# Two plain graph sums and the first transformer projection in one stage, with node operations in blocks of tiles, and the transformer sums zeroed after the first gathers are started

## The chip, the cores and the metric

The kernel runs on one core of a Trainium2 chip. The metric is device time in microseconds (us). The kernel before takes 5744.9 us, the median of three runs (5737.29 to 5744.96). The engines are TensorE (PE; its weight loads are listed as PEld), VectorE (DVE), ScalarE (ACT), GpSimd (POOL) and SyncE (SP, which issues most transfers; POOL issues the indirect ones).

## The reference

A graph of 3125 nodes with 128 features, 100000 edges sorted by target. Four layers follow one another, each on the normalised and rectified state of the node:

```python
h = max(layernorm(x), 0); x = x + L0(h)      # relations, attention, 32 edge types
h = max(layernorm(x), 0); x = x + L1(h)      # plain sum 1
h = max(layernorm(x), 0); x = x + L2(h)      # plain sum 2
h = max(layernorm(x), 0); x = x + L3(h)      # two transformer convolutions

L1: h * in_root, summed over the edges of each target (and the node itself), * out_root
L2: h * root2, summed over the edges of each target, * root2
L3: h = relu(h @ W_in + b_in); per layer l:
    q, k, v, skip = h @ [Wq, Wk, Wv, Wskip] + biases
    attention over the edges with softmax per target, gate against skip,
    batch norm over all nodes, relu, + h
```

The roots are powers of -1/2 of node degrees: `in_degree + 1`, `hist + 1` and `max(hist, 1)`.

## The kernel before, in words

The nodes lie in 25 tiles (NT) of 128 rows; `X`, `H` and `acc` hold all of them in SBUF, 25 x 128 elements in each of 128 partitions. Everything is float32.

Work is written in blocks (`nc.Block()`). Each engine has its own instruction list in a block, and all engines meet at its end, so nothing of a later block starts while a transfer or an engine of an earlier one is waited for. `by_vector` is a block with VectorE alone; `inverse_root` is one where ScalarE takes the square root and VectorE does a Newton step. Inside a block the order of an engine is the order of its list, and engines meet through semaphores. `link` makes VectorE wait for its own instruction before the next.

`pair_counts` (L856) makes, from the edges, the matrix of edge counts between every pair of node tiles, 625 matrices of 128 x 128, in HBM (`pair_matrices`). `pair_sums` (L966) then forms the plain sum of one layer: for each target tile 25 matrices are fetched by one transfer (1600 KB, a ring of three), 25 matmuls add into one bank of PSUM (eight banks in turn, `tile_sums`), and VectorE copies the bank to `acc` (L1000). The sum of a layer needs all 25 tiles of its input rows, so `pair_sums` is called twice, with node operations between.

The node operations go over all 25 tiles with one instruction each (128 x 3200): after the first sum `H + acc`, times a root, added to `X`, then `norm_relu` (L1166 to L1182), `inverse_root` for the next root, and the scaling of `H` (L853). After the second sum come `run_flags` (L1592, flags of the edge layout, independent of the sums), the residual, `norm_relu`, the turning of the rows by TensorE (`turn_nodes`, L1205, and ScalarE's copies L1212), the product with `W_in` (`project`, L1270 and L1281), the rectification, and `transformer_layer`: turning again, the product with the four 128 x 128 matrices in one (128 x 512), the storing of keys and values to HBM (`kv_conv`, L1228) and the edge term (L2552, L2553).

`conv_pass` (L1626) begins with a block in which VectorE zeroes two arrays of sums (`acc` and `more_sums`, L1711) and sets two small things. The next block is the pass itself: POOL gathers rows of `kv_conv` for 202 groups of four steps (808 indirect transfers, `gather_rows`, L1356) into four slots, VectorE forms scores from them, TensorE turns one-hot matrices and multiplies, and 25 groups later the weighted rows are added to the sums. The pass comes once in each of the two transformer layers.

## Time and profile before

| | us |
|---|---|
| median of three runs | 5744.9 |
| the profiled execution, time | 5756.4 |
| its span, first to last instruction | 5754.6 |
| PE busy | 3297.5 (57%) |
| DVE busy | 4012.6 (70%) |
| ACT busy | 2059.1 (36%) |
| POOL busy | 2483.0 (43%) |

The page gives the busy tenths of each engine in 40 slices of 144 us, with the clock granted to TensorE and the traffic:

```profile
PE   0783555555514843444669456666664466676763
DVE  5774777777558777777321567887887568778786
POOL 0003777777710000000000277777770477777760
PEclk6895666666657986777889667777776567778776
GB/s 104 267 381 156 149 149 149 149 151 147 154 62 87 187 100 134 148 147 147 219 192 242 80 180 199 200 200 200 201 197 47 105 190 200 203 196 203 197 181 41
```

How to read it: the stretch from slice 20 to slice 22 (2818 to 3254 us of the span) holds the two plain sums and what follows them up to the first gather of the first transformer layer. The two stretches of POOL at 7 behind it are the gathers of the two transformer passes. In rows of the timeline the columns are the start, the time, the engine, the line, the operation with output and input, the count, and in brackets the idle time before it with what ended it. The suffix "q" of an engine is its sequencer. In rows by stretches the columns are the stretch, its length, the busy time of each engine with the number of its instructions, the share of full speed that was granted to TensorE (1.00 is 2.4 GHz, 0.50 is 1.2 GHz), the share of the transfer engines and the traffic. A float32 matmul has two records.

### The profile page before, as it was taken

How to read it: one execution, taken by the hardware profiler on the slowest of the kernel's cores; microseconds unless marked ns; L12 is line 12 of the kernel's file. 1: busy time of each engine (PE TensorE's matmuls, PEld its weight loads, DVE VectorE, ACT ScalarE, POOL GpSimd, SP SyncE). 2: the span in 40 equal slices, each digit the busy share in tenths (PEclk: the TensorE clock that was granted, in tenths of full speed). 3: DMA queues.
4: the chain of work that ended last, by engine and by line, in shares of the span. 5: the costliest groups of instructions: out<-in, count | busy, mean ns of one | idle time of the engine just before them, and what ended most of it. 6: DMA issues, size and time to landing. Idle time of an engine off the chain costs nothing. (4 is left out here: it accounts for less than half of the span.)

```text
span 5754.6 us, 81933 instructions
## 1 busy us (share of the span) xinstructions
PE 3297.5 (57%) x19921; PEld 2749.0 (48%) x19952; DVE 4012.6 (70%) x11837; ACT 2059.1 (36%) x4997; POOL 2483.0 (43%) x2471
## 2 busy tenths in 40 slices
PE   0783555555514843444669456666664466676763
PEld 0332545554513642333569356655663355565652
DVE  5774777777558777777321567887887568778786
ACT  0673444444410002222100035555553034555552
POOL 0003777777710000000000277777770477777760
PEclk6895666666657986777889667777776567778776
DMA  3694555555523633333556266666661366666661
GB/s 104 267 381 156 149 149 149 149 151 147 154 62 87 187 100 134 148 147 147 219 192 242 80 180 199 200 200 200 201 197 47 105 190 200 203 196 203 197 181 41
DMA packets 607849, 955.07 MB, mean 166 GB/s; under 512 B 66136, under 2 KB 403464, under 8 KB 589786
## 3 DMA queue, kind: packets, MB, share of 16 engines
q1 hardware_dynamic: 484338, 625.01, 32.5%
q0 software_dynamic: 118064, 322.86, 20.1%
q8 instruction: 175, 2.87, 0.2%
q10 hardware_dynamic: 5048, 2.49, 0.2%
q14 instruction: 224, 1.84, 0.1%
HBM read 576.77 MB, written 373.33 MB: 165 GB/s over the span
## 5 line engine op out<-in xcount | busy, mean ns | idle before, releaser
L1356 POOL DMA_INDIRECT k_rows<-kv_conv,src_i x1616 | 1625.9, 1006 | 2315.5 <-DVEq L1872 1823.8
L1356 POOL DMA_INDIRECT k_rows<-fused_table,pidx_i x808 | 822.3, 1018 | 283.5 <-issue 170.6
L1903 PE MATMUL pQX<-QX,onehotT 128*128 x3232 | 671.9, 372 | 431.9 <-DVE weight_terms L1769 331.3
L1903 PEld LDWEIGHTS pQX<-QX,onehotT 128*128 128x128 f32 x3232 | 583.3, 267 | 495.2 <-issue 494.4
L1918 PE MATMUL pA<-summands,onehot_sum 128*128 128x136 f32 x3040 | 612.0, 362 | 269.1 <-DVE more_sums L1805 243.4
L1528 PE MATMUL pQX<-QX,onehotT 128*128 x1616 | 447.8, 448 | 464.2 <-DVE rule_scores L1493 449.6
L1968 ACT ACTIVATE away<-iota,dloc 128x128 f32<-128x128 f32 x1616 | 516.0, 390 | 542.7 <-PE pA L1918 534.9
L1918 PEld LDWEIGHTS pA<-summands,onehot_sum 128*128 128x128 f32 x3040 | 533.6, 256 | 326.3 <-issue 180.2
L1768 DVE TENSOR_TENSOR products<-k_rows,pQX 128x512 f32<-128x512 f32 x404 | 275.1, 681 | 494.7 <-DMA k_rows<-kv_conv,src_i 492.9
L1528 PEld LDWEIGHTS pQX<-QX,onehotT 128*128 128x128 f32 x1616 | 372.6, 289 | 486.7 <-issue 486.7
L902 DVE TENSOR_SCALAR onehot_src<-iota_half,bucket_local 128x128 bf16<-128x128 bf16 x1408 | 347.2, 247 | 163.2 <-PE counts_ps L928 157.3
L1991 ACT CAST onehotT<-pT 128x512 f32<-128x512 bf16 x404 | 236.2, 585 | 551.6 <-PE pT L1895 549.8
L920 PE MATMUL counts_ps<-zero_half 128*128 128x512 bf16 x322 | 127.6, 535 | 416.5 <-issue 297.6
L903 DVE TENSOR_SCALAR onehot_dst<-iota_half,bucket_local 128x128 bf16<-128x128 bf16 x1408 | 346.8, 246 | 0.0
L941 ACT COPY counts<-counts_ps 128x512 f32<-128x512 f32 x352 | 180.7, 600 | 461.5 <-PE counts_ps L928 461.5
L1488 DVE TENSOR_TENSOR products<-k_rows,pQX 128x512 f32<-128x512 f32 x202 | 138.7, 686 | 262.1 <-DMA k_rows<-fused_table,pidx_i 247.8
L992 PE MATMUL tile_sums<-H,pair_counts 128*128 128x128 f32 x2500 | 283.8, 278 | 61.3 <-DMA pair_counts<-pair_matrices 61.3
L992 PEld LDWEIGHTS tile_sums<-H,pair_counts 128*128 128x128 f32 x2500 | 283.4, 194 | 61.7 <-DMA pair_counts<-pair_matrices 61.7
L1972 ACT ACTIVATE onehot_sum<-away,ones 128x512 f32<-128x512 f32 x404 | 291.7, 722 | 13.1
L1569 ACT CAST onehotT<-pT 128x512 f32<-128x512 bf16 x202 | 118.3, 585 | 478.8 <-PE pT L1519 477.4
L1759 DVE TENSOR_TENSOR onehot<-iota,dloc 128x512 bf16<-128x512 f32 x408 | 279.0, 684 | 1.2 <-PEq L1706 1.2
L1772 DVE TENSOR_REDUCE sums<-products 128x16 f32<-128x512 f32 x404 | 277.0, 686 | 0.0
(481 smaller groups left out, 6337.1 us busy)
## 6 DMA issues: line engine op xcount, KB each, us to landing
second_halves<-k_rows SPq DMA_DIRECT2D x606, 256.0 KB, 3.0
v_rows_back<-second_halves SPq DMA_DIRECT2D x404, 256.0 KB, 4.1
fused_table<-fused_rows SPq DMA_DIRECT2D x200, 512.0 KB, 5.1
pair_matrices<-counts SPq DMA_DIRECT2D x88, 1024.0 KB, 3.8
pair_counts<-pair_matrices SPq DMA_DIRECT2D x50, 1600.0 KB, 6.3
rows<-second_halves SPq DMA_DIRECT2D x202, 256.0 KB, 2.9
k_rows<-kv_conv,src_i POOLq DMA_INDIRECT x1616
k_rows<-fused_table,pidx_i POOLq DMA_INDIRECT x808
```

The costliest lines, as they stand in the source:

```text
L902: dve.tensor_scalar(OHS[:, b, e, :], iota[:, :], local[:, 1, col], None, ALU.is_equal)
L903: ins = dve.tensor_scalar(OHD[:, b, e, :], iota[:, :], local[:, 0, col], None, ALU.is_equal)
L992: ins = pe.matmul(pS[:, t % 8, 0:D], A[:, t % RING, u, :], rows[:, u, :], start=u == 0, stop=u == NT - 1)
L1356: pool.indirect_dma_start(out=slots[:, g, e, :], out_offset=None, in_=table, in_offset=bass.IndirectOffsetOnAxis(ap=indices[:, k:k + 1], a ...
L1528: ins = pe.matmul(pQX[:, e, 0:D + XC], OT[:, b, e, :], net.QX[:, bass.ds(t, 1), 0:D + XC], start=True, stop=True)
L1759: dve.tensor_tensor(OH[:, (n - 1) % NG, :, :], wide(net.iota[:, :], 1, GS), wide(net.dloc[:, cols], 2, P), ALU.is_equal).then_inc(onehot_r ...
L1768: made = own(dve.tensor_tensor(PR[:, :, :], K[:, g, :, 0:D], pQX[:, :, 0:D], ALU.mult))
L1772: made = own(dve.tensor_reduce(R1[:, :, :], PR[:, :, :].rearrange("p e (h c) -> p e h c", h=H), AX, ALU.add))
L1903: ins = pe.matmul(pQX[:, e, 0:D + H], OT[:, (n - 1) % 2, e, :], net.QX[:, bass.ds(t, 1), 0:D + H], start=True, stop=True)
L1918: ins = pe.matmul(products_of(m, e), OS[:, b, e, :], M[:, b, e, :], start=True, stop=True)
L1968: ins = act.activation(away[:, e, :], net.iota[:, :], ACT.Abs, scale=-1.0, bias=net.dloc[:, col:col + 1])
L1972: act.activation(OS[:, b, :, :], away[:, :, :], ACT.Relu, scale=-1.0, bias=net.ones[:, 0:1]).then_inc(sum_onehot.sem, 1)
```

## The change

- `pair_sums` is gone. A new function `plain_layers` holds, in a single block, both sums, all node operations between and behind them, the products with `W_in` and with the four matrices of the first transformer layer, the storing of keys and values, and the edge term.
- Its node operations work on seven blocks of 4, 4, 4, 4, 4, 3 and 2 tiles (`node_blocks`), each in the list of VectorE as soon as the last tile of the block is summed. In the second sum the products of a block stand in TensorE's list a number of tiles late: turning 1, `W_in` 2, turning again 4, the 512-wide product 5; VectorE's parts 0, 3 and 6.
- The sums use two banks of PSUM instead of eight. The 50 fetches are one list; the seven stores of keys and values stand behind all of them in SP's list.
- All degree roots are made at once before `pair_counts` (a `[P, 3, NT]` array), and `run_flags` is called there too.
- In `conv_pass` the block that zeroes is gone. Its instructions stand in VectorE's list of the pass, behind the first two one-hots and ahead of the first scores. This holds for both transformer layers.
- `transformer_layer` turns, projects and makes the edge term itself only in the second layer.

```diff
-def pair_sums(net, rows):
+def node_blocks(net):
+    NT = net.NT
+    cuts = list(range(0, NT - 4, 4)) + [NT - 2, NT]
+    return [(b, cuts[b], cuts[b + 1]) for b in range(len(cuts) - 1)]
+
+def plain_layers(net, roots, XR, kv_table):
...
+    def ending(k, late):
+        return [blk for blk in blocks if blk[2] - 1 == k - late]
...
             def _(sp):
-                for t in range(NT):
+                for t in range(2 * NT):
                     if t >= RING:
                         sp.wait_ge(summed.sem, summed.after(t - RING + 1))
...
+                for b, a, z in blocks:
+                    sp.wait_ge(placed.sem, placed.after(z))
+                    sp.dma_start(tiles[:, a:z, :], KV[:, a:z, :]).then_inc(kept.sem, 16)
+                sp.wait_ge(kept.sem, kept.after(16 * NB))
             def _(pe):
+                def tile_sum(t, rows):
                     pe.wait_ge(fetched[t % RING].sem, fetched[t % RING].after(16 * (t // RING) + 16))
-                    if t >= 8:
-                        pe.wait_ge(taken.sem, taken.after(t - 7))
+                    if t >= 2:
+                        pe.wait_ge(taken.sem, taken.after(t - 1))
                     for u in range(NT):
+                        if t == NT:
+                            for b, a, z in blocks:
+                                if u == a:
+                                    pe.wait_ge(light.sem, light.after(b + 1))
...
+                for t in range(NT):
+                    tile_sum(t, H)
+                for k in range(NT + 6):
+                    if k < NT:
+                        tile_sum(NT + k, L)
+                    for b, a, z in ending(k, 1):
+                        pe.wait_ge(made.sem, made.after(b + 1))
+                        turn("rows", b, lambda j: M[:, b % 2, j, :], z - a)
+                    for b, a, z in ending(k, 2):
+                        pe.wait_ge(copied.sem, copied.after(turns["rows", b]))
...
+                    for b, a, z in ending(k, 4):
+                        pe.wait_ge(mapped.sem, mapped.after(b + 1))
+                        turn("h", b, lambda j: H[:, a + j, :], z - a)
+                    for b, a, z in ending(k, 5):
+                        pe.wait_ge(copied.sem, copied.after(turns["h", b]))
+                        if b:
+                            pe.wait_ge(placed.sem, placed.after(a))
...
             def _(dve):
+                def normed(n, a, z, to, scale=None):
+                    tmp = acc[:, a:z, 0:D]
+                    centre_rows(dve, link, X[:, a:z, :], to, tmp, st[:, :, a:z])
+                    dve.sem_inc(centred.sem, 1)
+                    dve.wait_ge(rooted.sem, rooted.after(n + 1))
...
                 for t in range(NT):
                     dve.wait_ge(summed.sem, summed.after(t + 1))
-                    dve.tensor_copy(net.acc[:, t, 0:D], pS[:, t % 8, 0:D]).then_inc(taken.sem, 1)
+                    dve.tensor_tensor(acc[:, t, 0:D], pS[:, t % 2, 0:D], H[:, t, :], ALU.add).then_inc(taken.sem, 1)
...
+                    for b, a, z in blocks:
+                        if t == z - 1:
+                            normed(b, a, z, L[:, a:z, :], roots[:, 2, a:z]).then_inc(light.sem, 1)
...
-        with nc.Block() as block:
-            @block.vector
-            def _(dve):
-                link = net.dve.on(dve)
-                for a in acc:
-                    dve.memset(a[:, :, :], 0.0)
-                dve.tensor_copy(half[:, :], net.ident[:, :])
-                link(dve.memset(state[:, :], -BIG))
...
                 dve.sem_inc(taken.sem, NG)
+                link(dve.tensor_copy(half[:, :], net.ident[:, :]))
                 onehot(1)
                 onehot(2)
+                for a in acc:
+                    dve.memset(a[:, :, :], 0.0)
+                link(dve.memset(state[:, :], -BIG))
...
+        net.row_flags = sb("row_flags", [net.HEADS, 2, net.NB * BATCH])
+        run_flags(net)
         pair_counts(net)
-        pair_sums(net, net.H)
...
+        plain_layers(net, roots, XR, kv_conv)
```

How TensorE's list changes. Before, from the end of `pair_counts` (`counts_ps`) on; a branch is the beginning or the end of a block, and each of the two sums is 625 matmuls:

```order
7499 L895 UNCONDITIONAL_BRANCH
7500 L985 UNCONDITIONAL_BRANCH
7501 L992 MATMUL tile_sums<-H,pair_counts 128x128 x625
7502 L976 UNCONDITIONAL_BRANCH
7503 L985 UNCONDITIONAL_BRANCH
7504 L992 MATMUL tile_sums<-H,pair_counts 128x128 x625
7505 L976 UNCONDITIONAL_BRANCH
7506 L1613 UNCONDITIONAL_BRANCH
7507 L1619 MATMUL run_flags_turned<-ident,run_flags_wide 4x64 x26
7508 L1600 UNCONDITIONAL_BRANCH
7509 L1199 UNCONDITIONAL_BRANCH
7510 L1205 MATMUL turned<-ident,node_tmp 128x128 x25
```

In the changed kernel, from the same place on (`light_rows` is the scaled input of the second sum, `block_rows` the normalised block behind it):

```order
7504 L1041 MATMUL tile_sums<-H,pair_counts 128x128 x625
7505 L1041 MATMUL tile_sums<-light_rows,pair_counts 128x128 x125
7506 L1049 MATMUL block_turned<-ident,block_rows 128x128 x4
7507 L1041 MATMUL tile_sums<-light_rows,pair_counts 128x128 x25
7508 L1065 MATMUL block_h<-weight_mats,block_rows_turned 128x128 x4
7509 L1041 MATMUL tile_sums<-light_rows,pair_counts 128x128 x50
7510 L1049 MATMUL block_turned<-ident,H 128x128 x4
7511 L1041 MATMUL tile_sums<-light_rows,pair_counts 128x128 x25
7512 L1049 MATMUL block_turned<-ident,block_rows 128x128 x4
7513 L1076 MATMUL projected<-weight_mats,block_h_turned 128x512 x4
```

There is no branch between the sums any more, and the turning and the products stand between tiles of the second sum. The end of the same list, from the last tile's 25 matmuls (row 7540) on:

```order
7540 L1041 MATMUL tile_sums<-light_rows,pair_counts 128x128 x25
7541 L1065 MATMUL block_h<-weight_mats,block_rows_turned 128x128 x3
7542 L1076 MATMUL projected<-weight_mats,block_h_turned 128x512 x4
7543 L1049 MATMUL block_turned<-ident,block_rows 128x128 x2
7544 L1065 MATMUL block_h<-weight_mats,block_rows_turned 128x128 x2
7545 L1049 MATMUL block_turned<-ident,H 128x128 x3
7546 L1076 MATMUL projected<-weight_mats,block_h_turned 128x512 x3
7547 L1049 MATMUL block_turned<-ident,H 128x128 x2
7548 L1076 MATMUL projected<-weight_mats,block_h_turned 128x512 x2
```

Behind the last tile 9 of the 25 512-wide products, 5 `W_in` products and 7 turnings are left. VectorE's list at the start of the transformer pass, before (the first row is the edge term):

```order
5860 L2553 TENSOR_REDUCE QX<-kv_nodes 128x25x4
5861 L2071 UNCONDITIONAL_BRANCH
5862 L1707 UNCONDITIONAL_BRANCH
5863 L1711 MEMSET acc 128x3400
5864 L1711 MEMSET more_sums 128x3400
5865 L1712 CAST ident_half<-ident 128x128
5866 L1713 MEMSET run_state 4x1
5867 L1706 UNCONDITIONAL_BRANCH
5868 L1743 UNCONDITIONAL_BRANCH
5869 L1759 TENSOR_TENSOR onehot<-iota,dloc 128x512 x2
5870 L1768 TENSOR_TENSOR products<-k_rows,pQX 128x512
```

And in the changed kernel:

```order
6046 L1156 TENSOR_REDUCE QX<-acc 128x2x4
6047 L1015 UNCONDITIONAL_BRANCH
6048 L1891 UNCONDITIONAL_BRANCH
6049 L2021 CAST ident_half<-ident 128x128
6050 L1907 TENSOR_TENSOR onehot<-iota,dloc 128x512 x2
6051 L2025 MEMSET acc 128x3400
6052 L2025 MEMSET more_sums 128x3400
6053 L2026 MEMSET run_state 4x1
6054 L1916 TENSOR_TENSOR products<-k_rows,pQX 128x512
```

The two large zeroings now stand behind the one-hots, in the block in which POOL gathers, and one end and beginning of a block is gone.

## Rows read from the trace of the kernel before

**Rows 1.** Busy time by stretches; the columns are named in the first line.

```profile
core 0: us, PE busy (x) PEld busy (x) DVE busy (x) ACT busy (x) POOL busy (x), PEclk, DMA share, GB/s
2824.00:2900.00 76.00, 76.00 (x683) 76.00 (x682) 4.07 (x14) 0.00 (x0) 0.00 (x0) 1.00 0.79 288
...
2960.00:3008.00 48.00, 0.00 (x0) 0.00 (x0) 35.28 (x28) 0.68 (x3) 0.00 (x0) 0.52 0.11 42
...
3150.50:3232.00 81.50, 40.31 (x174) 26.27 (x175) 58.96 (x139) 7.59 (x15) 0.00 (x0) 0.71 0.08 30
```

**Rows 2.** Timeline of the first sum: start, time, engine, line, operation, idle before.

```profile
2817.95 22.28 PE L992 MATMUL tile_sums<-H,pair_counts 128*128 128x128 f32 x181 [12.82 <-DMA pair_counts<-pair_matrices]
2825.64 0.29 DVE L1000 COPY acc<-tile_sums 128x128 f32<-128x128 f32 x1 [29.27 <-PE tile_sums L992]
...
2959.64 0.29 DVE L1000 COPY acc<-tile_sums 128x128 f32<-128x128 f32 x1 [5.29 <-PE tile_sums L992]
```

**Rows 3.** Timeline between the sums and at the end of the second.

```profile
3008.09 7.12 PE L992 MATMUL tile_sums<-H,pair_counts 128*128 128x128 f32 x41 [48.49 <-DMA pair_counts<-pair_matrices]
...
3150.25 0.29 DVE L1000 COPY acc<-tile_sums 128x128 f32<-128x128 f32 x1 [5.29 <-PE tile_sums L992]
...
3161.05 3.49 DVE L2503 TENSOR_TENSOR acc<-acc,degree_roots 128x3200 f32<-128x3200 f32 x1 [0.52 <-PEq L1600]
```

**Rows 4.** Timeline of the square root in a normalisation.

```profile
2988.48 0.18 DVE L1171 TENSOR_SCALAR stats<-stats 128x25 f32<-128x25 f32 x1
2989.15 0.23 ACT L1149 ACTIVATE stats<-stats 128x25 f32<-128x25 f32 x1 [27.77 <-PEq L2071]
2989.41 0.32 DVE L1155 RECIPROCAL stats<-stats 128x25 f32<-128x25 f32 x1 [0.75 <-ACT stats L1149]
```

**Rows 5.** Groups of instructions, costliest first: line, operation, count, busy us, mean ns.

```profile
L1768 DVE TENSOR_TENSOR products<-k_rows,pQX 128x512 f32<-128x512 f32 x404 | 275.1, 681 | 494.7 <-DMA k_rows<-kv_conv,src_i 492.9 <-PE pQX L1903 0.5
L1777 DVE TENSOR_TENSOR head_weights<-sums,weight_terms 128x16 f32<-128x16 f32 x404 | 68.1, 168 | 0.0
```

**Rows 6.** Timeline of turning and products behind the second sum.

```profile
3194.34 0.42 PEld L1205 LDWEIGHTS turned<-ident,node_tmp 128*128 128x128 f32 x4 [0.30 <-ACT hT L1212]
...
3196.10 5.82 PE L1270 MATMUL rows<-weight_mats,hT 128*128 128x128 f32 x50 [0.81 <-PEq L1198]
...
3211.55 21.70 PE L1270 MATMUL rows<-weight_mats,hT 128*128 128x512 f32 x50 [0.80 <-PEq L1198]
```

**Rows 7.** Timeline from the last store to the first score.

```profile
3234.19 0.36 SPq L1228 DMA_DIRECT2D kv_conv<-kv_nodes  x1
3237.92 3.49 DVE L2552 TENSOR_TENSOR kv_nodes<-QX,weight_rows 128x3200 f32<-128x3200 f32 x1 [3.76 <-PEq L1263]
3241.45 3.49 DVE L2553 TENSOR_REDUCE QX<-kv_nodes 128x100 f32<-128x3200 f32 x1
3246.21 2.89 DVE L1711 MEMSET acc<- 128x3400 f32 x1 [1.28 <-PEq L2071]
3249.76 2.89 DVE L1711 MEMSET more_sums<- 128x3400 f32 x1 [0.66 <-issue]
...
3254.16 1.30 POOL L1356 DMA_INDIRECT k_rows<-kv_conv,src_i  x1 [1613.66 <-DVEq L1872]
...
3261.09 0.69 DVE L1768 TENSOR_TENSOR products<-k_rows,pQX 128x512 f32<-128x512 f32 x1 [6.45 <-DMA k_rows<-kv_conv,src_i]
```

**Rows 8.** Timeline of the same place in the second transformer layer.

```profile
4512.16 3.49 DVE L2553 TENSOR_REDUCE QX<-kv_nodes 128x100 f32<-128x3200 f32 x1
...
4524.86 1.31 POOL L1356 DMA_INDIRECT k_rows<-kv_conv,src_i  x1 [210.16 <-DVEq L1872]
```

**Rows 9.** Busy time by stretches: a transformer pass, the relation sums, the second turning.

```profile
3500.00:3800.00 300.00, 207.84 (x1200) 184.87 (x1198) 242.98 (x709) 154.68 (x409) 230.84 (x228) 0.75 0.68 200
...
1850.00:2093.00 243.00, 199.96 (x1388) 167.96 (x1388) 190.39 (x684) 0.00 (x0) 0.00 (x0) 1.00 0.66 185
...
3204.00:3211.00 7.00, 5.83 (x25) 4.63 (x25) 0.40 (x1) 3.44 (x7) 0.00 (x0) 0.51 0.00 0
```

More of the change, by code:

```diff
@@ new lines, in _, with root, copy @@
+            @block.scalar
+            def _(act):
+                def root(n, a, z):
+                    act.wait_ge(centred.sem, centred.after(n + 1))
+                    act.sqrt(st[:, 0, a:z], st[:, 1, a:z]).then_inc(rooted.sem, 1)
+                def copy(what, b, to, n):
+                    act.wait_ge(turned.sem, turned.after(turns[what, b]))
+                    act.copy(to[:, 0:n * P], pT[:, 0:n * P]).then_inc(copied.sem, 1)
+                for b, a, z in blocks:
+                    root(b, a, z)
+                for k in range(NT + 6):
+                    for b, a, z in ending(k, 0):
+                        root(NB + b, a, z)
+                    for b, a, z in ending(k, 1):
+                        copy("rows", b, MT, z - a)
+                    for b, a, z in ending(k, 4):
+                        copy("h", b, HT, z - a)
```

177 lines of the change are left out of this document (118 added, 59 removed).

## The prediction

> **What bounds the kernel now.** I read the busy slices first, to find the place; then the busy time by stretches; then the timeline row by row from the first sum to the first score of the transformer pass. The slices show that no engine is full over the whole span, so shares over the span say nothing about this change. By stretches [rows 1] the place falls into three kinds. Inside a sum TensorE is busy 76.00 of 76.00 us at the full granted clock (1.00, which is 2.4 GHz), and the transfer engines have a share of 0.79: the sum is TensorE's. Between the sums, 48 us, TensorE has no instruction and VectorE works 35.28 us. Behind the second sum, 81.5 us, TensorE is busy for 40 and VectorE for 59, one after the other. So some 130 us hold only half a stream of work, and VectorE's part of it needs nothing that only the end of a sum gives, save for the last tiles.
>
> The clock of the stretch: the first sum starts at 2817.95 and its last bank is copied at 2959.64 + 0.29 [rows 2], 142.0 us; the second starts at 3008.09, its last copy ends at 3150.54, and the residual starts at 3161.05 [rows 3], so 48.2 us lie between the sums and 10.5 us of run flags behind them. The first gather is issued at 3254.16 [rows 7]. From the first matmul of the sums to that gather it is 436.2 us. That is what the change rewrites.
>
> **Part 1, the first sum: no change.** From the first to the last copy 24 tiles take 134.0 us, 5.58 us each [rows 2]; the first tile takes 7.7, 2.1 more. With two banks tile t+2 waits for the taking of tile t. VectorE's longest absence is a block's normalisation: five passes over 128x512 at 0.68 (a two-input row of that size, [rows 5]) with about 0.04 of hand-over are 3.6 us; eight small operations at 0.17 [rows 5] and the same hand-over 1.6; the square root trip, from 2988.66 to 2989.41 in [rows 4], 0.75. That is 5.9 us, with the taking and the update of X in front (0.29 each, [rows 2], and hand-over) 6.6. A bank has two tile times, 11.2 us. It isn't late. 142.0 us stay.
>
> **Part 2, the seam.** The last block (two tiles) has passes of about 0.42 (between 0.29 for 128 columns and 0.68 for 512): 2.3 + 1.6 + 0.75 + 0.65 = 5.3 us after the last tile. TensorE needs its rows only after 23 of 25 matmuls of the next tile, 5.1 us. 48.2 us become about 0.3. The fetch isn't late either: the 50 are one list with a ring of three. If everything hiding this failed, the end would be VectorE's 5.3 us in full; from below, nothing.
>
> **Part 3, the second sum.** 25 tiles at 5.58 are 139.6 us, without the slow first tile (142.45 before). TensorE's other work now stands in the same list and is not hidden by anything: it is the bound. Before the last tile's end, by the order, come 43 turnings at 0.105 at full clock (0.42 for four, [rows 6]), 4.5 us; 20 `W_in` products at 5.82/25 = 0.233, 4.7; 16 wide products at 21.70/25 = 0.868, 13.9 [rows 6]. Sum 23.1. Waits: a block's rows are ready 6.3 us after its last tile (5.7 without the scaling, and one taking), TensorE comes for them after 5.58 and the four turnings before, 6.0; that is 0.3 for each of six blocks, and once about 1 us for a copy by ScalarE where two turnings stand together. 3 us. VectorE's own work in four tile times (28 us) is 4 takings, 5.7, 1.1 for h, 3.5 for the projected rows and 1.5 for the edge term, 13 us: it keeps up. Part 3: 139.6 + 23.1 + 3 = 165.7.
>
> **Part 4, the tail.** After the last tile the last blocks go from engine to engine. I walk it: block 6 normalised at +5.1 us (TensorE meanwhile does three `W_in` products and four wide ones, until +4.2); h of block 5 at +6.0; the projected rows of block 4 are taken until +9.5 (0.86 a tile, as TensorE and VectorE went before in step, [rows 6]); its edge term +11.0; h of block 6 +11.7; block 5 projected by +12.1 and taken +14.3; its edge term +15.4; TensorE turns, ScalarE copies and TensorE projects block 6 until +15.9, taken +16.9. Then the last store: from its issue to the next block 3.7 us before (3234.19 to 3237.92, [rows 7]). 20.6 us. Ends: VectorE's work alone, 13 + 2 us of landing, 15 us; and with TensorE at half clock (7 turnings, 5 + 9 products, 9.6 us twice) and 0.2 us more for each of a dozen hand-overs, 33 us. I take 20.6, the walk with this trace's durations.
>
> **Part 5, to the first gather.** No edge term block, no zeroing block. In the second layer the reduction ends at 4515.65 and the gather starts at 4524.86 [rows 8], 9.2 us; Before, the gather came 1.4 us behind the second zeroing's end (3249.76 + 2.89, and 0.1 for the two small things, [rows 7]), one end of a block between them; the first zeroing itself stood 1.28 us behind a block end. What stays of the way is 1.4 to 2.2 us. I take 1.4 for the first layer (where the block end is in part 4) and 1.8 for the second: the second saves 7.4.
>
> Is the zeroing hidden? VectorE does 0.2 + 1.3 us of cast and one-hots and then two zeroings, 3.55 us from the first's start to the second's [rows 7], so up to 7.1. It is free again about 8.6 us after its start; the first group of rows lands 6.9 us after the first gather (3254.16 to 3261.09). So the first scores are up to about 1 us late. Nothing waits for them soon: POOL has four slots, 16 gathers at 300/228 = 1.3 us [rows 9], before it needs the first one back. POOL, with 230.84 busy of 300 and a gap behind each gather, sets the pace of the pass, so a pass that starts earlier ends earlier. Cost 0 us; between 0 and 7.1 for each pass.
>
> The page SBUF — State Buffer of the Trainium skill (section Who interferes with whom) says a VectorE instruction with at most one SBUF input outside the two-port modes does not contend with GpSimd, while two-port copies shut out its descriptor writing. The spacing of 3.55 us for 3400 elements is one element a cycle, which agrees with the zeroing being the harmless kind; no row has a zeroing beside a gather. Its trap applied to the zeroing would give the first rival.
>
> **Part 6, moved work.** The run flags cost 10.5 us as before [rows 3], now before the pair counts, alone again; about 1 more, since TensorE is not at full clock there. The roots in one array cost 0.7 there, and the two later ones are gone with the 48 us.
>
> **The sum.** 142.0 + 0.3 + 165.7 + 20.6 + 1.4 + 12.2 = 342.2 against 436.2: 94.0 saved. With 7.4 in the second layer 101.4. The span goes from 5754.6 to 5653, the profiled execution from 5756.4 to 5655. The median of the runs is 11.5 us under the profiled execution; 5744.9 - 101.4 = 5643.5. I forecast 5643.
>
> **Rivals.**
> 1. *The zeroing is not hidden under the gathers.* POOL's first issues are held, or the first scores come late and the slots with them. For it: no row shows the two side by side, and the first gather of each layer takes 1.31 us [rows 8]. Against: POOL needs no score for 16 gathers. Up to 7.1 us in each of two passes, 14 in all: 5657.
> 2. *VectorE's chain in blocks is much longer than its rows.* The node operations before were 25 tiles wide; now a block has 13 chained instructions with a fixed part each, and the change does not bring the overlap it is made of. At double the length, 11.8 us, banks come 1 us late at each of 14 blocks, TensorE waits 6 us for each of six blocks in the second sum, and the seam and tail grow by 5 each: 14 + 36 + 10 = 60 us of 101. Against: all its sizes lie between rows of this trace. 5703. At 1.3 times the length it is about 15 us, 5658.
> 3. *TensorE's clock falls.* The second sum is now cut by waits for VectorE and ScalarE. In the second turning the granted clock was 0.51 with TensorE's work in pieces behind a pause [rows 9]. If the whole second sum ran at 1.2 GHz, 139.6 + 23.1 would double: 163 us more, 62 us slower than before, 5806. It decides from 102/163, when over 63% of that stretch runs at the lower level. Against: the relation sums were busy for 200 of 243 us, with waits in each group, at 1.00 [rows 9]; pauses of 0.3 us are far shorter than the ones before the turning.
>
> On rival 3 the page TensorE: Matmul & The Clock Gate of the Trainium skill (section A second HAM failure mode: psum-queue depth-cycling) says that cycling through PSUM banks with small idles between groups can make the clock swing between its two levels. The change goes from eight banks to two and adds such waits, so the rule speaks against it; the relation sums and the wide products of this trace, which also cycle banks, don't show it.
>
> **How the numbers follow.** The forecast with its own spread (waits in part 3 between 0 and 10, the tail between 15 and 33, part 5 by 1, and 4 us between runs) 0.78: 5634 to 5661. Rival 1 in a measurable size 0.10, 5650 to 5657. Rival 2 0.09, 5658 to 5703. Rival 3 in full 0.02, in part 0.01. The range 5632 to 5664 leaves out most of rival 2 and all of rival 3, and the ends of the forecast's own spread. A measurement of this kernel can tell 0.2%, 11.5 us. Faster by more than that 0.97, within 0.01, slower 0.02.
>
> **What would show it.** Right: one row of TensorE from the first matmul of the sums with no pause over 1 us at the seam; 25 tiles of the second sum in 163 to 170 us at 1.00; the last key store issued 15 to 20 us after the last tile; the first gather 1.4 to 2.2 us behind the block end in both layers, with zeroings beside it and gathers 1.25 us apart; both passes as long as before. Wrong: TensorE idle by more than 1 us for `block_rows` or `acc`; a granted clock under 0.9 in the second sum; a gather over 2 us beside a zeroing; passes that grew by what the start gained.

## The result and the profile after

The changed kernel takes 5604.2 us, the median of four runs (5599.43 to 5609.24), against 5744.9 us (5737.29 to 5748.09, four runs) of the kernel before: ratio 0.9758, 95% interval 0.9746 to 0.9771. That is 140.7 us less. The forecast was 5643.5 us, 101.4 less, with a range of 5632 to 5664: the time lies below it. The direction and the forecast's steps at the sums held; 39 us came from a stage of which the change touches no line, only what stands ahead of it.

First the stretches of the changed kernel that answer to [rows 1, 9]: first sum, second sum, tail to the first gather, a stretch of the transformer pass.

```profile
2784.00:2926.00 142.00, 142.00 (x1249) 142.00 (x1249) 43.12 (x126) 1.23 (x6) 0.00 (x0) 0.98 0.80 298
2926.00:3090.20 164.20, 163.26 (x1370) 155.14 (x1368) 62.50 (x177) 7.33 (x18) 0.00 (x0) 1.00 0.67 243
3090.20:3109.30 19.10, 10.59 (x36) 4.91 (x34) 16.01 (x52) 1.43 (x4) 0.02 (x1) 1.00 0.18 62
3500.00:3800.00 300.00, 207.20 (x1185) 183.13 (x1185) 235.93 (x693) 153.30 (x404) 230.85 (x227) 0.74 0.69 200
```

TensorE is busy for 305 of the 306 us of both sums. The granted clock is 0.98 and 1.00, so rival 3 did not come about, and the transfer engines' share fell from 0.79 to 0.67 in the second sum, since TensorE now spends part of that time on other products. POOL in the pass is as it was, 230.85 us in 300.

The timeline of the changed kernel at the beginning of the sums, at the seam and at the end, which answers to [rows 2, 3]:

```profile
2783.71 16.50 PE L1041 MATMUL tile_sums<-H,pair_counts 128*128 128x128 f32 x121 [12.70 <-DMA pair_counts<-pair_matrices]
...
2914.84 11.44 PE L1041 MATMUL tile_sums<-H,pair_counts 128*128 128x128 f32 x101
...
2915.93 0.55 DVE L1323 TENSOR_REDUCE stats<-X 128x3 f32<-128x384 f32 x1
...
2920.19 0.56 DVE L1117 SCALAR_TENSOR_TENSOR light_rows<-acc,stats 128x384 f32<-128x384 f32 x1
...
2926.11 14.05 PE L1041 MATMUL tile_sums<-light_rows,pair_counts 128*128 128x128 f32 x123
...
2930.82 0.42 DVE L1117 SCALAR_TENSOR_TENSOR light_rows<-acc,stats 128x256 f32<-128x256 f32 x1
...
3084.50 5.75 PE L1041 MATMUL tile_sums<-light_rows,pair_counts 128*128 128x128 f32 x50
...
3090.36 0.35 DVE L1133 SCALAR_TENSOR_TENSOR X<-tile_sums,degree_roots,X 128x128 f32<-128x128 f32 x1 [6.45 <-PE tile_sums L1041]
```

The second sum's first row has no bracket: nothing ended an idle time before it. The last block's rows are ready at 2931.24, 5.1 us after the last tile of the first sum, and TensorE reaches them about then. The tail and the start of the pass, which answer to [rows 7]:

```profile
3105.86 0.36 SPq L1027 DMA_DIRECT2D kv_conv<-kv_nodes  x1
...
3106.32 0.42 DVE L1156 TENSOR_REDUCE QX<-acc 128x8 f32<-128x256 f32 x1
3108.46 0.23 DVE L2021 CAST ident_half<-ident 128x128 bf16<-128x128 f32 x1 [1.72 <-PEq L1015]
3108.72 1.29 DVE L1907 TENSOR_TENSOR onehot<-iota,dloc 128x512 bf16<-128x512 f32 x2
3109.28 0.95 POOL L1513 DMA_INDIRECT k_rows<-kv_conv,src_i  x1 [1476.05 <-DVEq L2020]
3110.54 0.95 POOL L1513 DMA_INDIRECT k_rows<-kv_conv,src_i  x1 [0.30 <-issue]
...
3110.67 2.89 DVE L2025 MEMSET acc<- 128x3400 f32 x1 [0.66 <-issue]
3111.79 0.95 POOL L1513 DMA_INDIRECT k_rows<-kv_conv,src_i  x1 [0.30 <-issue]
...
...
3114.22 2.89 DVE L2025 MEMSET more_sums<- 128x3400 f32 x1 [0.66 <-DMA k_rows<-kv_conv,src_i]
...
3117.16 0.69 DVE L1916 TENSOR_TENSOR products<-k_rows,pQX 128x512 f32<-128x512 f32 x1
```

And the same place in the second layer, which answers to [rows 8]:

```profile
4363.32 3.49 DVE L2677 TENSOR_REDUCE QX<-kv_nodes 128x100 f32<-128x3200 f32 x1
...
4368.24 0.96 POOL L1513 DMA_INDIRECT k_rows<-kv_conv,src_i  x1 [200.83 <-DVEq L2020]
```

The gathers ahead of the zeroing and beside it take 0.95 us each, and one starts 1.25 us after the other.

**Where the 154.1 us of the two profiled spans (5754.6 and 5600.5) went.** From the first matmul of the sums to the first gather 436.2 us became 325.6: 110.6 less. From the first gather of layer 1 to that of layer 2 1270.7 became 1259.0: 11.7 less. Ahead of the pair counts 4.8 us more (run flags and roots about 11 more, the stages before 6.3 less). From the second layer's first gather on 2.6 us more. And the stage of the pair counts, from its first matmul to the first matmul of the sums, took 599.5 us in place of 638.5: 39.0 less. Its code (lines 856 to 963) is the same in both kernels. Of the 154.1, 13.3 are the scatter of the two profiled runs about their medians.

**The rows on the pair counts.** In this stage VectorE makes 32 one-hots for each of 88 spans, TensorE adds up their products, ScalarE copies the counts out and SP stores them (1 MB each). The groups of the lists by line say what VectorE waits for; the number behind the bar is busy time and mean, then the idle time before, and what ended it. Before:

```profile
L902 DVE TENSOR_SCALAR onehot_src<-iota_half,bucket_local 128x128 bf16<-128x128 bf16 x1408 | 347.2, 247 | 163.2 <-PE counts_ps L928 157.3 <-PEq L912 5.9
```

After:

```profile
L902 DVE TENSOR_SCALAR onehot_src<-iota_half,bucket_local 128x128 bf16<-128x128 bf16 x1408 | 352.0, 250 | 123.5 <-PE counts_ps L928 117.4 <-PEq L912 6.0
```

VectorE's idle time fell by 39.7 us, which is the 39.0. Its work is the same (347.2 and 352.0 us busy), and TensorE's granted clock in the stage is too (0.72 and 0.73); so TensorE came sooner. The timeline of TensorE in that stage before:

```profile
2307.39 0.81 PE L920 MATMUL counts_ps<-zero_half 128*128 128x512 bf16 x3 [0.69 <-issue]
2308.04 1.48 PE L925 MATMUL counts_ps<-onehot_dst,onehot_src 128*128 128x128 bf16 x16
2309.43 0.48 PE L928 MATMUL counts_ps<-counts,ident 128*128 x2
2317.13 1.89 PE L920 MATMUL counts_ps<-zero_half 128*128 128x512 bf16 x4 [7.22 <-issue]
2318.81 1.63 PE L925 MATMUL counts_ps<-onehot_dst,onehot_src 128*128 128x128 bf16 x16
```

And after:

```profile
2312.14 1.89 PE L920 MATMUL counts_ps<-zero_half 128*128 128x512 bf16 x4 [6.88 <-issue]
...
2318.71 0.48 PE L928 MATMUL counts_ps<-counts,ident 128*128 x2
2325.26 1.49 PE L920 MATMUL counts_ps<-zero_half 128*128 128x512 bf16 x3 [6.07 <-DVE onehot_dst L903]
```

In these rows a span takes TensorE 2.5 to 3.6 us. Ahead of every second span it stands, for 7.3 us in the median before and 6.2 after; the profile puts this down to "issue" or to the instruction of VectorE that ended last. What stands there is line 915, with which TensorE's sequencer loads 17 registers (the 16 places of a span and one more) from a table in SBUF. Its records, by line: duration in ns, least, median and most. Before:

```profile
L915 PEldq TENSOR_LOAD <-span_table_row x88: 1352/3173/7467, 2177.5 to 2793.6; - x88
```

After:

```profile
L915 PEldq TENSOR_LOAD <-span_table_row x88: 1351/3036/7405, 2182.3 to 2759.0; - x88
```

The median hides the pattern, since loads are short and long in turn. One by one, the 44 loads of the even spans (0, 2, 4 and so on) take 1.36 us in the median in both kernels. The 44 of the odd spans take 7.2 us in the median before. After, they are mixed: 24 take between 5.6 and 6.0 us (and the very first 4.4), the others up to 7.4. All 88 together: 373.3 us before, 335.2 after, 38.1 less. A long load begins some 2.5 us after VectorE has begun a burst of 64 one-hots, and about when a store is issued. Two stores, one behind the other, cover nearly all of it (7.0 of 7.2 us before, 5.7 of 5.9 after, from issue to landing, medians). TensorE, in order, can do nothing until the load is over. VectorE ends its burst 1 to 2 us later, and waits for TensorE.

### The profile page after: what moved, and what is told of

The parts are those of the page before. It is cut to its first block and busy times, and to the rows that moved or that the text cites. A ratio compares the mean times of both kernels' runs of the same rounds, so it can differ in the third digit from the quotient of the medians.

```text
span 5600.5 us, 81915 instructions
## 1 busy us (share of the span) xinstructions
PE 3301.4 (59%) x19921; PEld 2752.8 (49%) x19952; DVE 4021.2 (72%) x11972; ACT 2063.0 (37%) x5007; POOL 2479.7 (44%) x2471
## 5 line engine op out<-in xcount | busy, mean ns | idle before, releaser
L2055 PEld LDWEIGHTS pQX<-QX,onehotT 128*128 128x128 f32 x3232 | 586.8, 268 | 497.3 <-issue 496.0
L902 DVE TENSOR_SCALAR onehot_src<-iota_half,bucket_local 128x128 bf16<-128x128 bf16 x1408 | 352.0, 250 | 123.5 <-PE counts_ps L928 117.4
L1961 DVE TENSOR_TENSOR summands<-v_rows_back,head_weights 128x512 f32<-128x512 f32 x404 | 276.7, 685 | 0.0
L2184 DVE TENSOR_SCALAR share_onehot<-iota,dloc,shares 128x128 f32<-128x128 f32 x808 | 224.5, 343 | 62.2 <-PE tile_sums L2208 59.0
```

Of the source, the lines that this page charges most:

```text
L902: dve.tensor_scalar(OHS[:, b, e, :], iota[:, :], local[:, 1, col], None, ALU.is_equal)
L1961: dve.tensor_tensor(M[:, b, :, 0:D].rearrange("p e (h c) -> p e h c", h=H), V[:, g, :, :].rearrange("p e (h c) -> p e h c", h=H), wide(sco ...
L2055: ins = pe.matmul(pQX[:, e, 0:D + H], OT[:, (n - 1) % 2, e, :], net.QX[:, bass.ds(t, 1), 0:D + H], start=True, stop=True)
```

## The experiments

Each was compared with the kernel before on the same chip; a ratio is to that; `back_dve`, `back_pe` and `a_no_store` have a single run each. "The stage" is the pair counts from first to last matmul: 625.7 us before, 586.8 after.

**1. Addresses alone.** The change moved the table of places by 6848 bytes in SBUF. `b_shift` is the kernel before with only that:

```diff
-        pair_counts(net)
+        with ExitStack() as shifted:
+            net.sb(shifted, "address_pad", [P, 1712])
+            pair_counts(net)
```

> The kernel before, with one change: 6848 bytes of every partition are left unused while the pair counts are made, so that their buffers and the table of places lie at the addresses that they have in the changed kernel. The stage of the pair counts took 638.5 us before (first matmul of the stage to first matmul of the sums) and 599.5 in the changed kernel, from the same code; TensorE's 88 loads of 17 registers took 373 us in all and 335. Theory A (addresses decide): the loads fall to about 335 us, the stage to about 600, the run from 5745 to about 5706. Theory B (what runs ahead of the stage, or its timing, decides; addresses do not): the loads stay at 373 us, the stage at 638, the run at 5745.

Measured: 5762.2 us, ratio 1.0016 (1.0007 to 1.0026); the stage 629.2 us, the loads 376.5. So this move explains nothing. It is a multiple of 16 bytes (428 times 16), which matters in experiment 6: it does not change where a span's words lie within 16 bytes.

**2. The run flags back.** `a_flags_back` is the changed kernel with the run flags behind the pair counts:

```diff
+        pair_counts(net)
         net.row_flags = sb("row_flags", [net.HEADS, 2, net.NB * BATCH])
         run_flags(net)
-        pair_counts(net)
```

> The changed kernel with the run flags back behind the pair counts, as before; the table of places then lies 192 bytes above its address of before instead of 6848. Theory A (addresses): unclear in size, since 192 of the 6848 bytes stay; if the loads return to 373 us and the stage to 638, the run is about 5643, which is what the prediction gave. Theory B (the run flags ahead of the stage set its rhythm): the same numbers, loads 373 us and 5643. Together with the shifted kernel it tells the two apart: if the shift alone does nothing and this returns the 38 us, it is B. If both kernels keep 335 us, the lower 192 bytes decide.

Measured: 5653.0 us, ratio 0.9828 (0.9812 to 0.9845); the stage 629.3 us, the loads 377.0, sums to gather 325.9. The 39 us are gone and all else stays: 100.5 us under the 5753.5 of before on that chip, 101.4 forecast.

```profile
L902 DVE TENSOR_SCALAR onehot_src<-iota_half,bucket_local 128x128 bf16<-128x128 bf16 x1408 | 348.5, 248 | 166.8 <-PE counts_ps L928 160.9 <-PEq L912 6.0
```

VectorE's idle time is back at 166.8.

**3. The run flags alone.** `b_flags_early` is the kernel before with nothing but the run flags ahead:

```diff
+        net.row_flags = sb("row_flags", [net.HEADS, 2, net.NB * BATCH])
+        run_flags(net)
         pair_counts(net)
         pair_sums(net, net.H)
...
-        net.row_flags = sb("row_flags", [HD, 2, net.NB * BATCH])
-        run_flags(net)
```

> The kernel before with the run flags alone moved ahead of the pair counts; nothing else is touched. Theory (what stands ahead of the pair counts in the lists of TensorE and VectorE sets the rhythm of the stage, and the loads of places in it): the stage shrinks from 625.7 us to 590 to 600 as in the changed kernel, the summed loads from 373 to 335 to 350, the time falls by 26 to 39 us, ratio about 0.994. Rival (it took the run flags together with the roots in one array, or with the other code of the changed kernel, to move the rhythm): stage 622 to 630, loads 370 to 377, ratio 0.999 to 1.001.

Measured: 5696.9 us, ratio 0.9909 (0.9892 to 0.9925), 49 us less than the 5746.3 of before on that chip. The stage took 568.4 us, 57.3 less, and the loads 316.8 us. That is in the direction expected, but outside the expected range (590 to 600 us).

```profile
L902 DVE TENSOR_SCALAR onehot_src<-iota_half,bucket_local 128x128 bf16<-128x128 bf16 x1408 | 346.9, 246 | 106.2 <-PE counts_ps L928 99.9 <-PEq L912 6.3
```

So the place of the run flags is enough, with none of the change's other code. A third of the whole gain can be had by moving two lines, but its size is not a property of the flags.

**4. Which part of the run flags.** They are 7 instructions of VectorE and 26 small turnings of TensorE. Onto experiment 2, `back_dve` puts a copy of VectorE's part ahead of the pair counts, `back_pe` a copy of TensorE's, both with results that nobody reads:

```diff
+        part_of_run_flags(net)
         pair_counts(net)
...
+            @block.tensor
+            def _(pe):
+                for k in range(2):
+                    for g in range(NB):
...
+                        ins = pe.transpose(pt[k][0:H, g // BANK, at:at + BATCH], net.iota[0:BATCH, 0:H],
+                                           net.ident[0:BATCH, 0:BATCH])
```

> The kernel with the flags back behind the pair counts (stage 627 us first to last matmul, loads 377 us in all), with VectorE's part of the run flags done a second time ahead of the pair counts: 7 instructions of VectorE, none of TensorE, about 9 us of its own. Theory P (the position of VectorE's code, and with it the moment when its next block of instructions is fetched beside a store, sets the rhythm): the loads fall to about 335 us and the stage to about 590. Theory Q (TensorE's position does): 377 and 627 stay. If it is neither (the time since the last stage, chance), 377 and 627 stay here and with TensorE's part too.

> The same with TensorE's part instead: 26 small turnings ahead of the pair counts, none of VectorE, about 3 us of its own. Theory Q (TensorE's code position): loads about 335 us, stage about 590. Theory P (VectorE's): 377 and 627.

Measured (one run each, and the stage from its profile): `back_dve` 5645.6 us, stage 621.1, loads 368.4. `back_pe` 5619.0 us, stage 596.0, loads 344.3. Against 629.3 in experiment 2, VectorE's part gives 8 us, TensorE's 33. The four kernels with the run flags behind the stage spread over 5 us (624.3 in experiment 7, 625.7, 629.2, 629.3), so the 8 say little and the 33 much: what stands ahead in TensorE's list carries most of it. VectorE's idle time in the stage goes with it: 166.8 us in experiment 2, 158.4 with VectorE's part, 132.8 with TensorE's.

These 26 turnings are over before the first load and leave nothing in SBUF that the stage reads. They move TensorE's later instructions to other places in its code, and may shift the engines' start against one another. Which of the two acts was not separated.

**5. What makes a load long.** Three kernels. `a_no_store` leaves out the stores of 86 of 88 spans and fills the matrices with zeros once ahead (some 120 us), so that the sums are of zeros. The edit without the filling:

```diff
-                    sp.dma_start(bk.pairs[:, bass.ds(col, SPAN * P)].rearrange("p (e q) -> p e q", q=P),
-                                 AS[:, b, 0:SPAN, :]).then_inc(kept[b].sem, 16)
+                    if n >= bk.SPANS - 2:
+                        sp.dma_start(bk.pairs[:, bass.ds(col, SPAN * P)].rearrange("p (e q) -> p e q", q=P),
+                                     AS[:, b, 0:SPAN, :]).then_inc(kept[b].sem, 16)
+                    else:
+                        sp.sem_inc(kept[b].sem, 16)
```

> The changed kernel with the stores of the count matrices left out (86 of 88; the matrices in HBM are filled with zeros once ahead of the stage, so the sums are of zeros; that filling adds about 150 us of its own outside the stage). VectorE's one-hots, TensorE's matmuls and loads and ScalarE's copies stay. Theory S (TensorE's load of 17 registers makes no progress while a store fills the transfer engines): all 88 loads take about 1.36 us beside VectorE's one-hots too, and the stage of 88 spans falls from 590 us (first to last matmul) to VectorE's own 64 one-hots at 0.163 us for each pair of spans, 10.4 us, about 470 us. Theory C (VectorE's one-hots slow the loads): 44 of them stay at 5.7 to 7.4 us and the stage at 560 us or more.

Measured: stage 489.8 us, loads 238.1, short 1.36 and long 4.05 (time 5627.9, with the filling).

```profile
L934 PEldq TENSOR_LOAD <-span_table_row x88: 1350/2710/4321, 2303.5 to 2786.2; - x88
```

Without the stores the odd spans' loads take 4.05 us (the last one 4.32) and the even ones' 1.36, as before. Neither theory holds. The stores account for some 3 of a long load's 7.2 us. But the rest is not VectorE's: here the even spans' loads run beside its one-hots too, for 0.5 us to their whole length, and all 44 take 1.35 to 1.38 us. The loads of spans 24 and 25, and then the same two stretches with the columns of [rows 1] (VectorE's busy time is the third):

```profile
L934 PEldq TENSOR_LOAD <-span_table_row x1: 1360/1360/1360, 2438.3 to 2438.3; - x1
L934 PEldq TENSOR_LOAD <-span_table_row x1: 4047/4047/4047, 2442.6 to 2442.6; - x1
```

```profile
2438.35:2439.71 1.36, 0.46 (x3) 0.27 (x2) 1.36 (x10) 0.87 (x2) 0.00 (x0) 1.00 0.00 0
2442.59:2446.64 4.05, 1.24 (x9) 0.94 (x7) 4.05 (x26) 2.05 (x4) 0.00 (x0) 0.80 0.02 4
```

VectorE is busy from end to end of both, and the second takes three times the first. What does tell them apart is where their words lie; experiment 6 shows it.

`a_load_hbm` reads the places from the table in HBM:

```diff
+        words = bk.table.rearrange("(a n) -> a n", a=1)
...
-                    pe.load(regs, table[0:1, n * WORDS:n * WORDS + SPAN + 1])
...
+                    pe.load(regs[0:cut], words[0:1, a:a + cut])
+                    if cut <= SPAN:
+                        pe.load(regs[cut:], words[0:1, a + cut:a + SPAN + 1])
```

> The changed kernel with TensorE's loads of places (17 registers for each span of 16 steps) taken from the table in HBM instead of its copy in SBUF. Beside VectorE's one-hots a load from SBUF took 5.7 to 7.4 us, with VectorE idle 1.36. Theory C (the loads are slowed at SBUF by VectorE, and every second one is on the path): loads from HBM all take about the same time whatever VectorE does. At 3.4 us each the stage falls by 44 x 3 = 130 us at most and the run to about 5500; at over 6 us each nothing is gained or it is slower, 5604 to 5650. Theory D (the loads are not on the path): the stage stays at 600 us whatever they take.

Measured: 5703.8 us, ratio 0.9918 (0.9901 to 0.9934), stage 678.3, loads 428.7: short 2.25, long 7.3. Short and long are again those of the even and the odd spans, whose words lie at the same places in the table in HBM. The other kernels with 17 registers agree: without the stores 97.1 us less in loads and 97.0 in the stage, in experiment 3 18.4 and 18.4. So the loads are on its path one for one.

```profile
L919 PEldq TENSOR_LOAD <-span_table x88: 1818/5116/8234, 2189.5 to 2858.6; - x88
```

`a_load_first` holds a store back until the load has passed:

```diff
                     pe.load(regs, table[0:1, n * WORDS:n * WORDS + SPAN + 1])
+                    pe.sem_inc(places.sem, 1)
...
                     sp.wait_ge(evicted.sem, evicted.after(n + 3))
+                    sp.wait_ge(places.sem, places.after(min(n + 3, bk.SPANS)))
```

> The changed kernel with one wait more for SP: the store of span n is issued only when TensorE has loaded the places of span n + 2, so a load and a store do not begin together. Theory S: each store starts about 1.4 us later, every load takes about 1.36 us instead of every second 6.2, TensorE begins a span when its one-hots are ready, and the stage is bound by VectorE (5.2 us a span) or by load and store in turn (1.4 + 4.0): 460 to 500 us instead of 590, the run about 5604 - 100 = 5505. Theory C: the loads stay long beside VectorE and the stores only come later: 590 us or up to 88 x 1.4 = 120 us more, 5604 to 5720.

Measured: 5574.7 us, ratio 0.968 (0.9664 to 0.9697), stage 544.6, loads 293.4.

```profile
L916 PEldq TENSOR_LOAD <-span_table_row x88: 1361/3186/5072, 2188.4 to 2725.5; - x88
```

The longest load fell from 7.4 to 5.1 us by waiting alone: a store now covers 2.0 us of a long load (4.8 us in the median) in place of 5.7. It covers 1.6 us of a short one, which takes 1.96 in place of 1.36. This kernel beats both, but by less than was expected: 45 us by the ratios, where 100 was the theory's figure, since the odd spans' loads stay long.

**6. A smaller load.** `a_packed` packs 16 places of four bits into three words, so that TensorE loads 4 registers; `a_packed_first` also has the wait of `a_load_first`.

```diff
-WORDS = SPAN + 2
...
+WORDS = PACKED + 2
...
-                    pe.load(regs, table[0:1, n * WORDS:n * WORDS + SPAN + 1])
+                    pe.load(regs, table[0:1, n * WORDS:n * WORDS + PACKED + 1])
...
+                        place = (word[e // PACK] >> (4 * (e % PACK))) & (SPAN - 1)
+                        pe.matmul(pC[:, b, bass.ds(place, 1), :], OHS[:, b, e, :], OHD[:, b, e, :], start=False,
...
```

> The changed kernel with the 16 places of a span packed into three words of six, six and four places of four bits: TensorE's sequencer loads four registers for a span instead of 17 and takes a place out of a word by a shift and a mask. The words are made once ahead of the stage by some 13 more small VectorE instructions, about 2.5 us. Theory (the load of 17 registers stands on the path of the stage, in step with the words that it reads): a load of 4 falls to a quarter, short 0.4 us and long 1.8, the sum from 335 to about 100 us, and the stage ends where VectorE's one-hots end it, as in the run without stores, 11.1 us for two spans: 490 to 500 us. The time falls by 85 to 95 us, to about 5515, ratio to the kernel before 0.959. Rival (a load's length is the store's and the one-hots' traffic, whatever its size): the long load stays at 5 to 7 us, the stage at 570 to 590, ratio 0.971 to 0.977, or above that by the 1400 shifts and masks of the sequencer, 0.05 us each.

> The same with, beside it, the store of a span held back until TensorE has loaded the places of the span after next. If the load is no longer on the path once it has four registers, the wait adds nothing and takes nothing: within 0.2% of the packed kernel. If a long load is still there without it (the rival of the packed kernel), it takes some 20 to 40 us off the packed kernel.

Measured: 5571.2 us, ratio 0.9696 (0.968 to 0.9712), and 5570.3 us, ratio 0.9687 (0.967 to 0.9703), both against 5746.3. They are alike, as expected. The load did what was expected, and more: 77.5 us for all, 0.33 or 1.00 for one (a quarter of 1.36 and of 4.05), and up to 1.35 where a store is beside it:

```profile
L926 PEldq TENSOR_LOAD <-span_table_row x88: 333/1000/1347, 2184.9 to 2732.7; - x88
```

The order of the short and the long ones has changed, and that shows what makes the difference. With 17 registers every second load was short; now every fourth is, in all 88 of both kernels, though the buffers are still used in turns of two. The loads of spans 28 to 31 of `a_packed_first`:

```profile
L927 PEldq TENSOR_LOAD <-span_table_row x1: 338/338/338, 2366.1 to 2366.1; - x1
L927 PEldq TENSOR_LOAD <-span_table_row x1: 997/997/997, 2371.9 to 2371.9; - x1
L927 PEldq TENSOR_LOAD <-span_table_row x1: 1002/1002/1002, 2378.4 to 2378.4; - x1
L927 PEldq TENSOR_LOAD <-span_table_row x1: 998/998/998, 2384.7 to 2384.7; - x1
```

A span has 18 words of 4 bytes in the table before, so span n begins at byte 72 n, a multiple of 16 for every even n. Here it has 5 words and begins at byte 20 n, a multiple of 16 for every fourth n. In each trace the short loads are those that begin at a multiple of 16 bytes from the table's start, and the others take three times as long where no store is beside them. Multiples of 8 are not enough: span 2 at byte 40 takes 1.01 us. Nor does it take VectorE or a store: the last load of `a_packed_first` (span 87) has neither beside it and takes 1.00 us. The rule is read off two layouts. Nobody ran the test that would settle it and is the cheapest way on, a table with 20 words for a span in place of 18. By the figures above all 17-register loads would then take 1.36 us, 2.0 beside a store; the stage would still need VectorE's 5.2 us for each of 88 spans, 458 us in all, so the gain is at most some 130 of the changed kernel's 586.8 us (an estimate).

The stage did not do what was expected: 554.2 us, not 490 to 500. The timeline shows why:

```profile
2306.18 1.89 PE L931 MATMUL counts_ps<-zero_half 128*128 128x512 bf16 x4 [0.75 <-issue]
2307.86 3.56 PE L937 MATMUL counts_ps<-onehot_dst,onehot_src 128*128 128x128 bf16 x16
2311.32 0.48 PE L940 MATMUL counts_ps<-counts,ident 128*128 x2
```

The 16 counting matmuls take 3.56 us in place of some 1.5. The shifts and masks stand between them on the sequencer, at (3.56 - 1.5) / 16 = 0.13 us for a shift and a mask together, 2.1 us for a span, about 180 for the stage. The load gave 258 us of sequencer time back (335.2 to 77.5) and the arithmetic took two thirds of that. The zero matmuls took another 20, at a granted clock of 0.62 in place of 0.73. A span now costs TensorE 6.3 us every time, more than VectorE's 5.2 (32 one-hots at 0.163 us), and is the bound. My expectation had priced a shift or mask at 0.05 us, and had this term on the rival's side alone.

**7. The zeroing alone.** `b_zero_late` is the kernel before with the zeroing behind the one-hots in the pass's block, as the change has it:

```diff
-                for a in acc:
-                    dve.memset(a[:, :, :], 0.0)
...
+                link(dve.tensor_copy(half[:, :], net.ident[:, :]))
                 onehot(1)
                 onehot(2)
+                for a in acc:
+                    dve.memset(a[:, :, :], 0.0)
+                link(dve.memset(state[:, :], -BIG))
```

> The kernel before with the zeroing part of the change alone: no block of zeroing, the two large zeroings stand behind the first one-hots of the transformer pass, in both layers. The prediction's step: 7.4 to 7.8 us less in each layer, gathers 1.25 us apart beside the zeroing, 5744.9 to about 5730. First rival of the prediction (the zeroing holds POOL or the first scores are late): nothing gained, 5744. A zeroing that only half hides: 5737.

Measured: 5735.1 us, ratio 0.9971 (0.996 to 0.9982), 17 us of 5753.5 (10 to 23 by the interval). Sums to first gather 429.3 in place of 436.2; first to second layer's gather 14.5 us shorter, of which the place itself is 7.4 (9.2 to 1.8) and 7 lie in the pass of this one profile. The zeroing is hidden, and rival 1 falls.

## Why the prediction was wrong

**The step that failed is part 6**, "now before the pair counts, alone again". I priced the run flags' own time at their new place (about 11 us) and took the stage behind them as unchanged because no line of it was touched. The sum had no term for the pair counts. They gave 39 us, as much as the distance between forecast and time (5643.5 - 5604.2 = 39.3). That the two agree to 0.3 us is partly luck: the other steps came out 5 us cheaper than forecast, and differences between single runs took that back. Experiment 2 shows it from the other side, experiment 3 with the flags alone. The stage's waits were in the trace of before (the group of line 902 says that VectorE stood 157.3 us for TensorE, and TensorE's own rows say 7.22 us of "issue"), but I read only the stages that the diff rewrites. From that trace one could have bounded what the stage has to give: at most about 157 us. The sign and size of the shift could not be had from it.

**Part 1 held:** 2783.71 to 2926.1 is 142.4 us, 142.0 forecast. Two banks cost nothing.

**Part 2 held:** no pause, 0.3 forecast; the last block was ready after 5.1 us, 5.3 forecast. A block of three tiles is done at +5.5 us from its last tile with 0.55 us for a pass. That rules out rival 2, a chain much longer than its rows.

**Part 3 held:** 3090.2 - 2926.1 = 164.1 us, 165.7 forecast. Work beside the sum was priced as it came (23.6 us of the 24.5 over 139.6, for 23.1 forecast); only the waits were 1 us where I took 3, as TensorE is idle for 0.9 us in all of it.

**Part 4 was near:** 18.3 us from the last tile to the block's end, 20.6 forecast. The last store was issued at +15.7 (3105.86), +16.9 forecast, and it landed faster: from its issue to VectorE's next block it took 2.6 us, where I took 3.7 from a larger transfer.

**Part 5 held:** 0.8 us in the first layer (1.4 forecast), 1.4 in the second (4366.81 to 4368.24; 1.8 forecast), so that place saved 7.8 us, 7.4 forecast. The gathers beside the zeroing kept their 0.95 us. The section Who interferes with whom of the page SBUF — State Buffer of the Trainium skill says that VectorE work with at most one SBUF input outside the two-port modes does not contend with GpSimd, and here a run shows it.

**Rival 3** had the clock falling; it stood at 1.00 in the second sum, with two banks in turn. What the page TensorE: Matmul & The Clock Gate of the Trainium skill (section A second HAM failure mode: psum-queue depth-cycling) says of a clock that swings when banks are cycled did not come about here.

The steps at the sums together were forecast 4.4 us too dear (325.6 against 330.0), the second layer's place 0.4. What else the spans differ by (6.3 us in earlier stages, 3.9 in the first pass, 2.6 in the last part) is in stages with no change in them, and within the 13.3 us by which the two profiled runs lie about their medians.

**What stays open.** That the pair counts' rhythm depends on TensorE's list ahead of them is shown; how is not. The loads of the two kernels lie at the same places of the table, and what differs is how long the stores beside each long load slow it. Until the load is out of the way, a move ahead of this stage can be worth tens of us: it took 568, 587, 596, 621, 624, 626 and 629 us with the same lines.

## What to carry to other kernels

A stage whose engines stand in a cycle with each other can have more than one rhythm, and moving unrelated work ahead of it picks another one. Before forecasting a moved step, look at the stage that it is put ahead of: a wait of 100 us there on an "issue" is a term with both signs. When such a stage gives a gain, look for the wait itself, because the wait can be taken away on purpose (here a store held back, or fewer registers, for 42 and 33 us less in the stage) and the gain should then hang less on chance; whether it does was not run.

A load of registers stands in an in-order list like a matmul. When its durations fall into classes, list them one by one against the index of the loop and the byte that each starts at before blaming what runs beside it: a thing that is always there beside the long ones, as VectorE's one-hots were in the first traces, need not be the cause. Loading less is worth it, but unpacking costs the same sequencer, and is to be priced in a trace before it is taken as small.

## What the runs showed of the hardware

- A load of 17 registers by TensorE's sequencer from SBUF took 1.36 us where its words begin at a multiple of 16 bytes from the table's start, and 4.05 us, three times that, where they do not (`a_no_store`); of 4 registers 0.33 and 1.00 us (`a_packed_first`). VectorE's one-hots beside it did not change that.
- Stores of 1 MB beside such a load lengthen it: 4.05 us became 7.2 before (stores beside 7.0 of it) and 4.8 in `a_load_first` (beside 2.0 of it). From HBM the same 17 took 2.25 and 7.3 us.
- The 26 small turnings ahead of a stage, over before it begins, made it 33 us shorter (one run).
- A shift and a mask for the address of a matmul together made each of 16 matmuls 0.13 us later.
- Zeroing of 3400 float32 elements in each partition beside indirect transfers changed neither: 2.89 us, and gathers of 0.95 us, 1.25 us apart.
